# Handing the first four heads' parts from tile to tile, with early dummy products and later second halves

**Profiler page.** One profiled execution on the slowest core, in us unless ns is written; L12 is line 12 of the kernel. 1 busy time (PEld: TensorE's weight loads), 2 busy tenths in 40 slices (PEclk: granted clock), 3 DMA queues, 4 the chain that ended last, 5 costly groups with the idle time before them and its releaser, 6 DMA issues.

```text
span 717.4 us, 10185 instructions
## 1 busy us (share of the span) xinstructions
PE 677.0 (94%) x3628; PEld 337.8 (47%) x3628; DVE 546.0 (76%) x1201; ACT 418.1 (58%) x538; POOL 162.8 (23%) x244
## 2 busy tenths in 40 slices
PE   4898999999999999999999999989999999999878
PEld 2433433454555555554554555544444444444345
DVE  3687887788888688886788887867498849996274
ACT  2246676855345744557345573375876677767755
POOL 6115244541001220122201221023130221021032
PEclk9999999999999999999999999989999999999989
DMA  7968669424120242302502053131722060300001
GB/s 237 253 162 311 191 212 293 108 46 134 45 74 2 46 133 44 75 2 81 126 17 75 9 130 85 33 89 44 177 60 61 1 177 24 82 2 18 1 15 45
DMA packets 39026, 66.74 MB, mean 93 GB/s; under 512 B 5184, under 2 KB 13888, under 8 KB 38720
## 3 DMA queue, kind: packets, MB, share of 16 engines
q1 hardware_dynamic: 38128, 65.57, 32.9%
q10 hardware_dynamic: 848, 0.53, 0.3%
HBM read 38.29 MB, written 27.26 MB: 91 GB/s over the span
## 4 chain that ended last, share of the span: by engine, by line
PE 79%; ACT 8%; DVE 5%; DMA 3%; issue 3%; SPq 1%; POOL 1%; ACTq 0%; DVEq 0%
PE psO L860 15%; PE psS L822 14%; PE psX L773 8%; PE psT L846 8%; PE psX L923 6%; PE psX L899 4%; PE psX L924 4%; PE psX L925 4%; PE psX L793 3%; ACT pt L1106 3%; PE psX L978 2%; DVE mx L1320 2%; PE psX L879 2%; PE psX L970 2%; DMA qs<-mt 1%
## 5 line engine op out<-in xcount | busy, mean ns | idle before, releaser
L1106 ACT ACTIVATE pt<-psT 128x1024 f32<-128x1024 f32 x250 | 255.6, 1022 | 203.6 <-PE psT L846 201.7
L1320 DVE TENSOR_REDUCE mx<-psS 128x1 f32<-128x512 f32 x512 | 325.3, 681 | 50.8 <-PE psS L822 50.7
L822 PE MATMUL psS<-ks,qs 48*128 48x512 f32 x512 | 142.6, 499 | 2.3 <-DVE mx L1320 2.1
L860 PE MATMUL psO<-pt,vg 128*32 128x512 f32 x1024 | 137.7, 610 | 0.3 <-ACT pt L1106 0.3
L846 PE MATMUL psT<-qs,ks 50*128 50x512 f32 x500 | 111.0, 412 | 4.5 <-DMA qs<-mt 2.5
L822 PEld LDWEIGHTS psS<-ks,qs 48*128 48x128 f32 x512 | 56.6, 184 | 120.9 <-issue 63.3
L1467 DVE SCALAR_TENSOR_TENSOR xs<-psX,coef,xs 128x256 f32<-128x256 f32 x128 | 61.8, 483 | 28.4 <-PE psX L925 24.7
L623 POOL TENSOR_TENSOR parts<-qf,parts 128x512 fp32r<-128x512 f32 x30 | 38.4, 1280 | 110.0 <-ACT parts L1050 110.0
L642 POOL TENSOR_SCALAR lnw<-mv 128x4 f32<-128x4 f32 x14 | 3.2, 227 | 261.5 <-DVE mv L1210 261.5
L846 PEld LDWEIGHTS psT<-qs,ks 50*128 50x128 f32 x500 | 50.3, 186 | 17.3 <-ACT pt L1106 9.3
L923 PE MATMUL psX<-moeh,xh 128*128 128x512 f32 x128 | 58.0, 454 | 0.0
(11 more groups left out here) (143 smaller groups left out, 780.1 us busy)
## 6 DMA issues: line engine op xcount, KB each, us to landing
ks<-kd SPq DMA_DIRECT2D x64, 192.0 KB, 3.8
qs<-qd SPq DMA_DIRECT2D x64, 192.0 KB, 4.7
kd<-parts SPq DMA_DIRECT2D x16, 512.0 KB, 3.0
qd<-parts SPq DMA_DIRECT2D x16, 512.0 KB, 2.7
kd<-parts SPq DMA_DIRECT2D x16, 256.0 KB, 3.5
qd<-parts SPq DMA_DIRECT2D x16, 256.0 KB, 3.4
ctxb<-in_ctxT SPq DMA_DIRECT2D x7, 512.0 KB, 5.1
xs<-in_x SPq DMA_DIRECT2D x4, 512.0 KB, 6.4
```

Source lines behind the costliest of these rows:

```text
L822: mm(psS[:, i % 3, :], qs[at:at + KR, 2 * g + a, k * P:(k + 1) * P], ks[at:at + KR, 2 * g + a, :], start=True, stop=True).then_inc(pe_s, 1)
L860: i = mm(psO[32 * j:32 * j + 32, :], vg[:, p % 2, k, g * GH + j, :], pt[:, s % RING, j, :], start=k == 0, stop=k == NT - 1, tile_position= ...
L1106: a(pt[:, G % RING, 2 * half:2 * half + 2, :], t_home(n("T")), ACT.Exp, scale=SCALE).then_inc(a_exp, 1)
L1320: v.tensor_reduce(mx[:, w // GH % 2, r, col:col + 1], psS[:, i % 3, :], AX.X, ALU.max).then_inc(v_max, 1)
```

**Starting point.**

| What | Before |
|---|---|
| Median of three runs | 717.14 us (717.03 to 720.74) |
| Profiled execution, its own time | 719.21 us |
| Its span in the profile | 717.4 us |
| Mean granted TensorE clock | 0.986 |
| Busy share of the span: TensorE, VectorE, ScalarE, GpSimd | 94%, 76%, 58%, 23% |
| Busy from 28.00 to 43.30 us: TensorE, VectorE | 15.21, 14.67 us |
| DMA share from 16.00 to 28.00, and from 28.00 to 43.30 us | 0.89, 0.98 |
| One tile's statistics and their aggregation | 0.41 and 0.18 us |

**Computes.**

```python
x = x + tanh(g_xattn[0]) * xattn(layernorm(x), ctx, Wq, bq, Wk, bk, Wv, bv, Wo, bo)
x = x + tanh(g_ffn[0])   * moe(layernorm(x), router_w, router_b, expert_weights)
x = x + tanh(g_xattn[1]) * xattn(layernorm(x), ctx, ...)
x = x + tanh(g_ffn[1])   * bitlinear(gelu(bitlinear(layernorm(x), w1)), w2)

def xattn(query, key, ...):            # per batch and head, head width 16
    q, k, v = query @ Wq.T + bq, key @ Wk.T + bk, key @ Wv.T + bv
    return softmax(q @ k.T / 4) @ v    # then @ Wo.T + bo
```

**Patch.** The first halves of the keys and queries of the first batch no longer go wholly through memory. The parts of the first four heads are copied by DMA straight from the tile `parts` into `ks` and `qs` (DIRECT), six copies of 16 rows for each of two pairs of heads and each operand; the upper 64 rows are still stored (FIRST), for the second group's reload. The second halves, K and Q (0, 1), are projected within the lead, and with them the second batch's statistics, normalisation and transposes, two loads and the reload of group 1 move there. VectorE makes the low parts of the first keys and queries, GpSimd those of the second. Fourteen dummy products (EARLY) run on a tile that VectorE fills first; the first batch's rows are loaded in two halves over two queues; its transposes go to the free tile `psT`, and its two copies are divided between ScalarE and VectorE. GpSimd's start is reordered, half of the filling of `vg` goes to VectorE, and the gates' tanh moves back in ScalarE's order.

```diff
@@ -96,8 +96,16 @@
             put(p, s + c * step, (kind, (*args, c)))
 
     lead = -1
-    put(lead, 21, ("RELOAD", (0, 2)))
-    put(lead, 22, ("RELOAD", (0, 3)))
+    put(lead, 21, ("SPLIT", ("K", 0, 1)))
+    put(lead, 22, ("RELOAD", (0, 1)))
+    put(lead, 23, ("SPLIT", ("Q", 0, 1)), *[("LD", (one,)) for one in ("bo", "x2")])
+    put(lead, 25, ("RELOAD", (0, 2)))
+    put(lead, 26, ("RELOAD", (0, 3)))
+    for t in range(NT):
+        put(lead, 22 + t, ("ST", (1, t)))
+    put(lead, 25, ("LNC", (1, 0, NT)))
+    put(lead, 27, ("LNN", (0, 1, 0, NT)))
+    pair(lead, 29, "XT", step=0)
     put(lead, 31, ("BOB", ()))
     for t in range(NT):
         st(0, t, 2, t)
@@ -229,13 +237,11 @@
 
 def table():
 
-    out = [("ST", (0, t)) for t in range(NT)] + [("LNE", (0, 0, NT)), ("LND", (0, 0, NT)), ("SPLIT", ("K", 0, 0)), ("LNV", ())]
-    out += [("SPLIT", ("K", 0, 1))] + [("XT", (c,)) for c in range(NC)]
-    out += [("SPLIT", ("Q", 0, 0)), ("RELOAD", (0, 0)), ("RELOAD", (0, 1))]
-    out += [("ST", (1, t)) for t in range(NT)] + [("LNC", (1, 0, NT)), ("SPLIT", ("Q", 0, 1))]
-    out += [("LD", (one,)) for one in ("bo", "x2")]
-    out += [("VV", (0, 0)), ("VV", (0, 1)), ("LNN", (0, 1, 0, NT))]
-    out += [("WARM", (5,))] + [("XT", (c,)) for c in range(NC)]
+    out = [("ST", (0, t)) for t in range(NT)] + [("LNE", (0, 0, NT)), ("LND", (0, 0, NT)), ("EARLY", (14,))]
+    out += [("SPLIT", ("K", 0, 0)), ("DIRECT", ("K", 0, 0)), ("DIRECT", ("K", 1, 0)), ("LNV", ())]
+    out += [("HX", (0,)), ("HX", (1,)), ("KLOW", ()), ("VG", ()), ("DIRECT", ("K", 0, 1)), ("DIRECT", ("K", 1, 1))]
+    out += [("SPLIT", ("Q", 0, 0)), ("DIRECT", ("Q", 0, 0)), ("DIRECT", ("Q", 0, 1)), ("DIRECT", ("Q", 1, 0))]
+    out += [("DIRECT", ("Q", 1, 1)), ("FIRST", ()), ("TANH", ()), ("VV", (0, 0)), ("VV", (0, 1)), ("WARM", (5,))]
     work = work_table()
     for slot in range(-2 * LEAD, 2 * H * (NP + 1)):
         G, half = slot // 2, slot % 2
...
         HQ_OPS = 4
-        POOL_ID, POOL_KS, POOL_HALFS, POOL_VG, POOL_ALL = 2, 3, 6, 7, 11
+        POOL_ID, POOL_NEGM, POOL_HALFS, POOL_KS, POOL_VG, POOL_ALL = 2, 6, 7, 8, 10, 11
 
         split_no = {}
         for kind, args in table():
             if kind == "SPLIT":
                 split_no[args] = len(split_no)
 
+        FIRST_K, FIRST_Q = split_no["K", 0, 0], split_no["Q", 0, 0]
+        DIRECT = 6 * 16
+
         def by_dve(i):
 
-            return i in (split_no["Q", 0, 0], split_no["Q", 0, 1])
+            return i in (FIRST_K, FIRST_Q)
 
         def dve_parts(i):
             return sum(by_dve(k) for k in range(i))
...
@@ -481,6 +497,16 @@
 
         def tokens(a, b):
             return a[b].rearrange("(t p) d -> p t d", p=P)
+
+        def first_rows(queue, what, a, low):
+            i, stack, sm = (FIRST_K, ks, d_kk) if what == "K" else (FIRST_Q, qs, d_qq)
+            for k, part in enumerate((0, 0, 1) if what == "K" else (0, 1, 0)):
+                if part != low:
+                    continue
+                for r in range(2):
+                    at = (2 * a + r) * DH
+                    queue.dma_start(stack[HALF * r + k:HALF * r + KR - 2 + k:3, a, :].bitcast(F32),
+                                    parts[at:at + DH, i % 2, part, :]).then_inc(sm[a], 16)
 
         block = ctx.enter_context(nc.Block())
 
...
@@ -493,7 +519,7 @@
                 sp.dma_start(dst, src).then_inc(sm, 16)
 
             def init():
-                load(xs[:, 0], tokens(x, 0), d_x[0])
+                load(xs[:, 0, 0:2], tokens(x, 0)[:, 0:2], d_x[0])
                 load(wk[0][:], weight(Wk[0]), c_k[0])
                 load(wq[0][:], weight(Wq[0]), c_q[0])
                 load(xs[:, 1], tokens(x, 1), d_x[1])
...
@@ -540,19 +566,40 @@
 
             def split(what, p, c):
                 i = n("SPLIT")
+                if by_dve(i):
+                    return
                 at, pr = (kd if what == "K" else qd)[p], parts[:, i % 2]
-                if by_dve(i):
-                    if due(v_split, dve_parts(i + 1)):
-                        sp.wait_ge(v_split, dve_parts(i + 1))
-                else:
-                    if due(p_split, pool_parts(i + 1)):
-                        sp.wait_ge(p_split, pool_parts(i + 1))
+                if due(p_split, pool_parts(i + 1)):
+                    sp.wait_ge(p_split, pool_parts(i + 1))
                 if what == "Q":
                     sp.dma_start(at[c, :, 0:2, :], pr[:, 0:2, :]).then_inc(d_p[i % 2], 16)
                     sp.dma_start(at[c, :, 2, :], pr[:, 0, :]).then_inc(d_p[i % 2], 16)
                 else:
                     sp.dma_start(at[c, :, 0:2, :], pr[:, 0:1, :].to_broadcast([P, 2, S])).then_inc(d_p[i % 2], 16)
                     sp.dma_start(at[c, :, 2, :], pr[:, 1, :]).then_inc(d_p[i % 2], 16)
+
+            def direct(what, a, low):
+                i = FIRST_K if what == "K" else FIRST_Q
+                if due(c_pool, POOL_KS):
+                    sp.wait_ge(c_pool, POOL_KS)
+                if low:
+                    if due(v_split, dve_parts(i + 1)):
+                        sp.wait_ge(v_split, dve_parts(i + 1))
+                elif what == "Q" and a == 0:
+                    return
+                else:
+                    if due(a_split, act_parts(i + 1)):
+                        sp.wait_ge(a_split, act_parts(i + 1))
+                first_rows(sp, what, a, low)
+
+            def first_store():
+                upper = slice(GH * DH, P)
+                low = parts[upper, FIRST_K % 2]
+                sp.dma_start(kd[0, 0, upper, 0:2, :], low[:, 0:1, :].to_broadcast([GH * DH, 2, S])).then_inc(d_p[FIRST_K % 2], 16)
+                sp.dma_start(kd[0, 0, upper, 2, :], low[:, 1, :]).then_inc(d_p[FIRST_K % 2], 16)
+                low = parts[upper, FIRST_Q % 2]
+                sp.dma_start(qd[0, 0, upper, 0:2, :], low[:, 0:2, :]).then_inc(d_p[FIRST_Q % 2], 16)
+                sp.dma_start(qd[0, 0, upper, 2, :], low[:, 0, :]).then_inc(d_p[FIRST_Q % 2], 16)
 
             def reload(p, g):
                 c, r0 = g // 2, g % 2 * GH * DH
...
@@ -600,18 +647,22 @@
                     pool.wait_ge(c_pool, 1)
                 g.affine_select(out=identf[:], in_=identf[:], compare_op=ALU.not_equal, fill=1.0, base=0,
                                 pattern=[[-1, P]], channel_multiplier=1).then_inc(c_pool, 1)
-                g.memset(ks[:].bitcast(F32), -1.0).then_inc(c_pool, 1)
+                g.memset(identb[:], 0.0).then_inc(c_pool, 1)
+                if due(c_pool, 3):
+                    pool.wait_ge(c_pool, 3)
+                g.affine_select(out=identb[:], in_=identb[:], compare_op=ALU.not_equal, fill=1.0, base=0,
+                                pattern=[[-1, P]], channel_multiplier=1).then_inc(c_pool, 1)
                 g.memset(ones[:], 1.0).then_inc(c_pool, 1)
                 g.memset(negm[:], -MAGIC).then_inc(c_pool, 1)
                 g.memset(halfs[:], -0.5).then_inc(c_pool, 1)
-                g.memset(vg[:], 1.0).then_inc(c_pool, 1)
-                g.memset(identb[:], 0.0).then_inc(c_pool, 1)
-                if due(c_pool, 8):
-                    pool.wait_ge(c_pool, 8)
-                g.affine_select(out=identb[:], in_=identb[:], compare_op=ALU.not_equal, fill=1.0, base=0,
-                                pattern=[[-1, P]], channel_multiplier=1).then_inc(c_pool, 1)
+                g.memset(ks[:].bitcast(F32), -1.0).then_inc(c_pool, 1)
                 g.iota(iota8[:], pattern=[[1, NE]], base=0, channel_multiplier=0,
                        allow_small_or_imprecise_dtypes=True).then_inc(c_pool, 1)
+
+            def value_ones():
+                if due(v_xn, NT):
+                    pool.wait_ge(v_xn, NT)
+                g.memset(vg[:, 1], 1.0).then_inc(c_pool, 1)
                 g.memset(mp[:, :, MP * GH * NT:P], 0.0).then_inc(c_pool, 1)
 
...
@@ -746,10 +797,6 @@
                 sm, mult, add = freed[kind]
                 last[b] = (sm, n(kind, mult, add))
                 return psX[:, b, :]
-
-            def init():
-                if due(c_pool, POOL_ID):
-                    pe.wait_ge(c_pool, POOL_ID)
 
             def split(what, p, c):
                 l = p // B
...
@@ -762,6 +809,8 @@
                         pe.wait_ge(c_q[l], 16)
                     if due(a_xt, n("XT")):
                         pe.wait_ge(a_xt, n("XT"))
+                    if due(a_hx, 1):
+                        pe.wait_ge(a_hx, 1)
                     w, src = wq[l], xnt
                 else:
                     if due(c_k[l], 16):
@@ -770,6 +819,9 @@
                         pe.wait_ge(d_ctx[p % 2], 16 * (ctx_of(p) // 2 + 1))
                     w, src = wk[l], ctxb[:, p % 2]
                 for k in range(NC):
+                    if what == "Q" and k:
+                        if due(v_hx, 1):
+                            pe.wait_ge(v_hx, 1)
                     i = mm(o, w[:, k, c * P:(c + 1) * P], src[:, k, :], start=k == 0, stop=k == NC - 1)
                 i.then_inc(pe_split, 1)
...
```

(115 more changed lines are left out.)

**Estimate beforehand.** Score products were bound by the first stack's landing, then VectorE's 0.63 us per row maximum. Of 7.3 us won, the lead returns most; the first transposed product comes 3.7 us earlier, at 39.4, so 717.1 becomes 713.4 us, range 709.8 to 716.4.

**Outcome.** The kernel now needs 1.4% more time.

The change makes the kernel slower: 727.68 us (median of four runs, 727.08 to 729.38) beside 717.63 us for the kernel before on the same chip. The ratio is 1.0135, 95% interval 1.0101 to 1.0169. The two profiled executions took 727.64 and 719.21 us by their own times, and their spans are 725.9 and 717.4 us, so the traces have 8.5 us to explain; the execution profiled before was itself 1.6 us above its kernel's median.

The account below looks back on a forecast made before the run.

Parts of the forecast that it names:

- the trip through memory and the second key half leave the head's chain: Head, before the first score product: removing both brings that product to about 20.7 us instead of 28.0, 7.3 us won.
- I put the lead at 18 to 19 us: First score to first transposed product: 15.1 us before, plus four moved statistics (2.4 us) and two projections of 1.97 us.
- What the head saves at the first transposed product is what the end should save: Behind the head TensorE is busy almost throughout, so 3.7 us saved there takes 717.1 to 713.4 us.
- The way to the other side: Sync queue: second stack's stores arrive late, maxima issued 4 us later, gain lost, warm-up work paid in addition: 718 us.

**Why the prediction was wrong.**

The forecast was 713.4 us, 3.7 us faster; the kernel takes 727.68, 10 us more than before.

**What held.** That the trip through memory and the second key half leave the head's chain: the first score product was forecast at 20.7 us instead of 28.0, and came at 19.96. That the size came so near is in part luck, as two terms missed in opposite directions. The normalisation was counted half a microsecond sooner than its old end at 13.90 us and ended at 10.37, since the first statistics ran at 4.35 us (before at 6.36), with the rows loaded in two halves over two queues, and the normalisation itself took 1.38 us instead of 2.42. From there to the first score product 7.3 us were counted and 9.6 passed: the query parts lay ready at 15.08 us, and their copies, of which the sync queue issued one every 0.63 us, had landed 4.9 us later, where 3.7 were counted. No run took these terms apart.

**The step that failed: "I put the lead at 18 to 19 us".** The lead, from the first score product to the first transposed product, took 28.15 us, before 15.10. This is the main cause of the slowdown: 8.06 us were won ahead of the first score product and 13.05 lost between it and the first transposed product. (The sum also had a slip: it put the first transposed product at 39.4 us, 0.3 us before the maxima that it reads were to land.) Two things make up the 13.05 us, in the order in which the runs took them out.

- *Transfers that arrive late, 3.8 us.* The sync queue was counted as free to issue the maxima's copy at 37 us, landed at 39.7. The maxima lay ready at 39.54 us, and their copy was issued at 43.38 and landed at 48.06. Ahead of it stand eight of the small copies (5.0 us of issuing from 17.2 us on), the stores of the first parts, whose landing frees the buffer that the second key half needs, that half's store, and then three groups' reloads; group 2's reload of queries waited in the queue until the second query half's store landed at 39.08 us. Group 1's reload came late as well, and TensorE stood 3.46 us for it. With this reload moved ahead of the second key half's store, and the reloads of groups 2 and 3 behind the maxima, the lead took 24.32 us, the first transposed product came at 43.98 instead of 48.11, and the kernel stood at a ratio of 1.0048 instead of 1.0135. Either move alone did less: with the first alone the product stayed at 48.27, with the second alone it came at 45.36. In the kernel with both moves the clock had also fallen ahead of the second key half's projection, which took 3.35 us instead of 1.98, so the 3.8 us are what the moves bring after this cost.
- *Moved work and the clock that it cost, 9.2 us.* The forecast added the work at its best price, 2.4 us of statistics and two projections of 1.97 us, let them overlap although TensorE and VectorE were both busy for nearly all of the old lead, and left out the two transposes that moved with them. With the second batch's statistics and normalisation put back ahead of the lead, on top of both moves, the lead took 21.04 us instead of 24.32, and the kernel was as fast as before (0.9993, 0.9969 to 1.0017). Of the 5.9 us that remain over the old lead, the trace shows two projections (3.42 and 1.98 us) and two transposes (1.09) on TensorE, and behind them VectorE, which takes the row maxima, waits 3.26, 1.57 and 0.67 us for the next score products. No run took these out by themselves.

**The granted clock was left out.** It was 1.00 in the whole lead before, and the forecast took that for given. The moved statistics stretch the lead's slots, TensorE is busy 5.27 of the 6 us up to 34 us (5.98 before), and the clock falls to 0.50 for ten microseconds. That the stand for group 1's reload, which ends at 37.25 us, wasn't needed for it is shown by the kernel with both transfers moved: busy 5.57 of the 6 us, no wait there over 0.6 us, and the clock fell at 34 all the same. With the statistics put back, or with four unread products for two in six of the slots, TensorE was busy for all 6 us and the clock stayed at 1.00; the second edit, made on top of both moves, brought the first transposed product 2.1 us forward and made the lead 2.5 us shorter. The Trainium skill, "TensorE: Matmul & The Clock Gate", section "Part 1: The HAM clock gate", says that the clock follows how busy the engine has been recently; these stretches agree with that. The busy share alone doesn't tell when it falls, though: with 26 more unread products put into the two stands of the changed kernel, TensorE was busy 5.48 of the 6 us from 32 to 38 us and the clock stayed at 1.00. What decides between these cases stays open.

**"What the head saves at the first transposed product is what the end should save"** held only in part: 4.99 us of delay there became 8.5, by 2.0 us in the eight slots behind it (2.9 us of half clock, less 0.9 us by which the wait at their end was shorter) and 1.5 us in a further fall near 95 us. In the other direction it failed as well: with the normalisation put back, the kernel was no faster than the old one, although in its profiled execution, which took 725.96 us, 6.4 us above its median, the first transposed product came 2.15 us before that of the old kernel. The copy of the second group's maxima was issued 3.0 us sooner there but took 4.85 us to land instead of 2.72, so that the second group's first transposed product came only 0.9 us before. TensorE waited 2.67 us for it and the clock fell, where the old kernel waited 1.42 us and it did not; it fell again near 91, 163 and 422 us, where it stayed at 1.00 in the profiled execution of the old kernel. Why it falls behind one such wait and not behind the other stays open.

**The way to the other side** that the forecast named was the right one: the second halves' stores held back by the first parts' buffers (ScalarE began to read the second key half's product at 26.14 us, 2.5 us after TensorE had ended it, when the first keys' store had landed), the maxima late. It was priced at 4 us of delay and 718 us in all; their copy was issued 6.4 us after the forecast time, and the work and the clock were not in it.

**What to carry to other kernels.**

Work that leaves the front of a pipeline and goes into its fill phase is paid at the price of that phase: look first at which engines are already busy throughout it, since work added to them does not overlap. Count for each in-order queue what now stands ahead of the transfer that ends the phase, and write the time at which that transfer is issued and at which it has landed. A small transfer that a busy engine waits for belongs ahead of large ones that are needed later, since issuing it sooner behind them can gain next to nothing (here 2.6 us sooner, landed 0.2 us later). Two dummy products to a slot kept the clock up while a slot took 1.2 us; where moved work made the slots 1.7 us long, it fell in four of five kernels. When work of another engine is added to the slots, look at the granted clock.

**What the runs showed of the hardware.**

- For the copies of the maxima the place in the queue counted, not the time of issue. Copies of 8 KB each, issued at 43.38 us behind two groups' reloads, landed at 48.06; issued at 40.78 behind the same reloads they landed at 48.23; issued at 39.40 ahead of them they were there when TensorE asked at 45.36. The Trainium skill, "DMA: Bandwidth & Descriptors", section "Queues, rings and completion order", says that the descriptors of one issuing engine are consumed in ring order on each DMA engine; the late landings at 48.06 and 48.23 us behind 192 KB reloads agree with that. The DMA engines were also busy throughout then (share 1.01 from 37.25 to 46.04 us); no run tells the order in the queue from that load, as with a copy issued over the other queue.
- Issuing a copy of 16 rows (32 KB) from tile to tile took 0.59 us of the issuing queue in the chain of waits, while a pair of 192 KB reloads in the old kernel mostly took 0.78 to 0.91 us, so about 0.4 each. Twenty of the 24 copies went through one queue and filled it from 9.6 to 22.2 us.
- TensorE's clock fell to its lower level, 1.2 GHz, in the lead without a long stand (busy 5.57 of 6 us before the fall), stayed up in another kernel at 5.48 of 6 us, and fell after stands of 1.67 to 2.31 us ahead of the first score product in four of the changed kernels, but not after stands of 1.76 us in two others; what decides there is open. In the kernel with the normalisation put back, two executions with a mean granted clock of 0.990 had spans of 713.1 and 714.0 us, and three with 0.979 had 719.3 to 719.7: the falls that one execution has and another has not are worth more than the 3.7 us that were forecast. Eight executions of the old kernel with 0.990 on the same chip had 715.2 to 717.4 us.
